# Two low parts moved to VectorE and a split residual in the cross attention of a decoder layer

## The chip, the cores and the metric

The kernel runs on 8 cores of one Trainium2 chip. Each core computes one batch element (128 tokens of width 512) by itself; no core talks to another. The metric is device time in microseconds of the slowest core.

## The reference, cut to what matters

Three blocks follow one another, each with a residual and a layer norm without scale or shift.

```python
x = layernorm(x + self_attention(x))                 # 32 heads of 16, 8 of keys and values, rotary, causal
x = layernorm(x + cross_attention(x, context))       # 32 heads of 128, 4 of keys and values
x = layernorm(x + ffn(x))                            # x @ base_w.T + base_b + a mixture of 8 low-rank experts, top 2
```

Cross attention is most of the work. Its keys and values are projections of the 128 rows of the context and of the 128 rows of x together (256 keys), its queries are `x @ Wq` with Wq of 512 x 4096, and its output is `out @ Wo` with Wo of 4096 x 512.

## The kernel before, in words

**Precision.** Large matrix products run in fp32r, one pass of TensorE. To keep fp32 accuracy an operand is split in a high part, which is its rounding to fp32r, and a low part, which is the operand minus its high part. A product of two such operands is three fp32r products: low by high, high by low, high by high. Where no split is worth it the kernel multiplies plain fp32.

**Weights.** The cross attention's weights come as 18 blocks of 512 x 512, each in four pieces of 128 x 512 (a piece is `(n, j)`): block 0 keys, block 1 values, then blocks of queries and of outputs mixed. Blocks 2, 3 and 4 are the queries of the first three groups of four heads, so block 4 is the third query block; from there outputs and queries alternate. SyncE brings a block from HBM into one of four buffers (`raw`) by one DMA, once GpSimd has made the low parts of the block that had the buffer (line 303). ScalarE makes the high parts (`weights_high`, line 755) in the order of the blocks, in portions written by hand between its other work; the high parts of blocks 0 and 1 are GpSimd's. GpSimd makes all 72 low parts, one subtraction each (line 359), in the order of the blocks, and does little else until it is through. It counts them in the semaphore `w_split`, on which SyncE and TensorE wait.

**Order of the work.** Every engine runs a list that is written out by hand. After self attention and its layer norm (`x1`), TensorE projects keys and values of the context (`cxh`, `cxl` are its two parts) and of `x1`, then the first two query blocks, and then goes through a loop of 16 steps, u = 0 to 15; a step serves two heads. In step u TensorE transposes the queries of a coming group (even steps), makes the scores of step u + 1 (`cross_scores`), transposes the probabilities of step u (`cross_transpose`), projects half of a coming query block, multiplies some heads' outputs by the output weights (`cross_outs`, as many as `OUT_HALVES[u]` says; one is three products), and weighs the values of step u (`cross_values`). All output products of all steps add up in one bank of PSUM, `XY`. The last step differs: two heads' outputs come before the transposes. After its values, the residual is added to `XY` by a plain fp32 product of `x1` with an identity matrix (line 724), and then come the last two heads. Then a layer norm and the ffn follow.

**Around TensorE.** In step u ScalarE makes the high part of the transposed probabilities (`xpth`), the exponentials of step u + 1 (line 853), and on odd steps brings a query block from PSUM (`qraw`); then come up to four high parts of weights, while there are any. VectorE splits the values' result of the step before (`xoh`, line 1122, and `xol`), takes the maximum of the scores of u + 1 (line 1101), makes the low part of the transposed probabilities (`xptl`), and normalizes the probabilities of u + 1 (`xp`, line 1110), for which TensorE's transposes of the next step wait. All of VectorE's larger low parts (helper `low`, line 966) read one operand from a bank of PSUM. At the start of cross attention VectorE makes the low parts of the values (`vl`) and keys (`kl`) of the context, of the keys of `x1`, and of the first queries (`xql`), and then the loop begins.

Of the kernel before, what the change touches and what calls it, by code (L numbers as in the profile page):

```python
# [18 lines left out]
F32R = mybir.dt.float32r  # L19
# [7 lines left out]
P = 128  # L27
# [47 lines left out]
RAWS, SPLITS = 4, 6  # L75
EARLY = 4
OUT_SLOTS = 4
OUT_HALVES = [0] + [2] * 6 + [1] * 5 + [3] * 3 + [2]


def decoder(nc, x, xt_in, context, sa_wq, sa_wkv, sa_wo, stream, lora, base_b, table, out):
    with ExitStack() as ctx:
# [28 lines left out]
        cx_raw = sbuf("cx_raw", [P, C, T])  # L111
        cxh = sbuf("cxh", [P, C, T], F32R)
        cxl = sbuf("cxl", [P, C, T], F32R)
        kraw = sbuf("kraw", [P, D])
        kh = sbuf("kh", [P, XG, KEYS], F32R)
        kl = sbuf("kl", [P, XG, KEYS], F32R)
# [63 lines left out]
        first_keys_in, first_values_in = sem("first_keys_in"), sem("first_values_in")  # L180
        bias_in, stored = sem("bias_in"), sem("stored")
        w_hi, w_hi_pool, w_split = sem("w_hi"), sem("w_hi_pool"), sem("w_split")
        xt_landed, k_ready, v_ready, q_ready = (sem(n) for n in ("xt_landed", "k_ready", "v_ready", "q_ready"))
        roped_k, roped_q, v_copied = sem("roped_k"), sem("roped_q"), sem("v_copied")
        kt_ready, kt_copied, qt_ready, qt_copied = (sem(n) for n in ("kt_ready", "kt_copied", "qt_ready", "qt_copied"))
# [11 lines left out]
        xs_done, xmax_set, xexp_done, xp_normed = (sem(n) for n in ("xs_done", "xmax_set", "xexp_done", "xp_normed"))  # L197
        xpt_ready, xpt_hi, xpt_split = sem("xpt_ready"), sem("xpt_hi"), sem("xpt_split")
        xo_ready, xo_hi, xo_split, xout_done = (sem(n) for n in ("xo_ready", "xo_hi", "xo_split", "xout_done"))
        x2_ready, x2t_ready = sem("x2_ready"), sem("x2t_ready")  # L200
        x2t_copied = [sem(f"x2t_copied{a}") for a in range(2)]
        base_skip, bias_set = sem("base_skip"), sem("bias_set")
# [64 lines left out]

        PIECES = [(n, j) for n in range(BASE) for j in range(C)]
        POOL_PIECES = [(n, j) for n in (XK, XV) for j in range(C)]
        ACT_PIECES = [piece for piece in PIECES if piece not in POOL_PIECES]  # L270

        def piece_no(n, j):
            return n * C + j + 1

        def HIGH_SET(n, j):

# [4 lines left out]
        @block.sync  # L281
        def _(sp):
            def query_weights(a, half):
                chunks = slice(half * C // 2, (half + 1) * C // 2)
                sp.dma_start(wq[:, a, chunks, :], sa_wq[a, :, chunks, :]).then_inc(wq_in[2 * a + half], 16)  # L285

            sp.dma_start(xt[:], xt_in).then_inc(xt_landed, 16)
            query_weights(0, 0)
            sp.dma_start(consts[:], table).then_inc(consts_in, 16)
            query_weights(0, 1)  # L290
            sp.dma_start(wkv[:, :, 0:KD], sa_wkv[:, :, 0:KD]).then_inc(wk_in, 16)

            sp.wait_ge(wq_in[0], 16)
            query_weights(1, 0)
            sp.wait_ge(wq_in[1], 16)
            query_weights(1, 1)
            sp.wait_ge(wk_in, 16)
            sp.dma_start(wkv[:, :, KD:2 * KD], sa_wkv[:, :, KD:2 * KD]).then_inc(wv_in, 16)
            sp.dma_start(cx_raw[:], context).then_inc(cx_in, 16)  # L299
            for n in range(NW):  # L300
                if n >= RAWS:

                    sp.wait_ge(w_split, C * (n - RAWS + 1))
                if n == LORA:
                    sp.dma_start(flat(raw[n % RAWS][:])[:, 0:D + C * AG], lora).then_inc(raw_in[n % RAWS], 16)
                elif n == XK:

                    sp.dma_start(raw[n][:, 0:C // 2, :], stream[n][:, 0:C // 2, :]).then_inc(first_keys_in, 16)
                    sp.dma_start(raw[n][:, C // 2:, :], stream[n][:, C // 2:, :]).then_inc(raw_in[n], 16)
                elif n == XV:  # L310

                    sp.dma_start(wo[:], sa_wo).then_inc(wo_in, 16)
                    sp.dma_start(raw[n][:, 0:C // 2, :], stream[n][:, 0:C // 2, :]).then_inc(first_values_in, 16)
                    sp.dma_start(raw[n][:, C // 2:, :], stream[n][:, C // 2:, :]).then_inc(raw_in[n], 16)
                else:
                    sp.dma_start(raw[n % RAWS][:], stream[n]).then_inc(raw_in[n % RAWS], 16)
                if n == BASE:

                    sp.wait_ge(proj_ready, 1)
                    for row in range(BIAS_ROWS):  # L320
                        sp.dma_start(bias[row:row + 1, :], base_b).then_inc(bias_in, 16)
            sp.wait_ge(left_set, 1)
            sp.dma_start(out[:, HALVES[0]], y[:, HALVES[0]]).then_inc(stored, 16)
            sp.wait_ge(stored, 32)

        @block.gpsimd
        def _(pool):
# [14 lines left out]
                pool.memset(onepad[:, part * HD:(part + 1) * HD], float(part == 1)).then_inc(made, 1)  # L342
            pool.memset(ones[:], 1.0).then_inc(made, 1)
            pool.memset(eps[:], EPS).then_inc(made, 1)


            pool.wait_ge(cx_in, 16)
            pool.tensor_copy(cxh[:], cx_raw[:]).then_inc(cx_hi, 1)  # L348
            pool.wait_ge(cx_hi, 1)
            pool.tensor_tensor(cxl[:], cx_raw[:], cxh[:].bitcast(F32), ALU.subtract).then_inc(cx_split, 1)  # L350
            for n, j in PIECES:
                if (n, j) in POOL_PIECES:
                    if j < C // 2:
                        pool.wait_ge(first_keys_in if n == XK else first_values_in, 16)
                    else:
                        pool.wait_ge(raw_in[n], 16)
                    pool.tensor_copy(piece(wh, n, j), piece(raw, n, j)).then_inc(w_hi_pool, 1)  # L357
                pool.wait_ge(*HIGH_SET(n, j))
                pool.tensor_tensor(piece(wl, n, j), piece(raw, n, j), piece(wh, n, j).bitcast(F32),  # L359
                                   ALU.subtract).then_inc(w_split, 1)  # L360
# [21 lines left out]
        def _(pe):  # L382
# [144 lines left out]
            def project_keys(src, chunks=range(C)):  # L527
                for c in chunks:
                    if src == 0:
                        if c == 0:  # L530

                            pe.wait_ge(exp_done, NS - 1)
                        pe.wait_ge(cx_split, 1)
                        pe.wait_ge(w_split, piece_no(XK, c))
                    else:
                        pe.wait_ge(x1_split, 2)
                    mm = run(KB[src][:], times_block(*((cxh, cxl), (xth, xtl))[src], XK, (c,)), c == 0, c == C - 1)
                    if c == C - 1:
                        mm.then_inc(k_done, 1)

            def project_values(src, chunks=range(C)):
                for c in chunks:
                    if src == 0:
                        if c == 0:

                            pe.wait_ge(at_copied, C)
                        pe.wait_ge(w_split, piece_no(XV, c))
                    elif c == 0:
                        pe.wait_ge(v_split, 1)
                    mm = run(VB[:], times_block(*((cxh, cxl), (xth, xtl))[src], XV, (c,)), c == 0, c == C - 1)  # L550
                    if c == C - 1:
                        mm.then_inc(v_done, 1)
# [15 lines left out]
            def project_queries(b, halves=(0, 1)):  # L568
                n = q_block(b)
                for half in halves:  # L570
                    pe.wait_ge(w_split, piece_no(n, 2 * half + 1))
                    if half == 0:
                        if b == 0:
                            pe.wait_ge(x1_split, 2)
# [49 lines left out]
            def cross_out(u, heads=(0, 1)):  # L624
# [1 line left out]
                n, slot = o_block(u // 2), u % OUT_SLOTS  # L626
                pe.wait_ge(xo_hi, u + 1)
                if u % 2 == 0:
                    pe.wait_ge(w_split, piece_no(n, C - 1))
                high, low = [], []  # L630
                for j in heads:
                    cols, h = slice(j * T, (j + 1) * T), 2 * (u % 2) + j
# [4 lines left out]
                mm = run(XY[:], low, False, (u, heads[-1]) == (NU - 1, 1))  # L637
                if heads[-1] == 1:
                    mm.then_inc(xout_done, 1)

            next_half = itertools.count()

# [63 lines left out]
            for u in range(NU):  # L706
                b = u // 2 + 2
                if u == 0:
                    cross_transpose(0)
                if u % 2 == 0 and b - 1 < QBLOCKS:  # L710
                    transpose_queries(b - 1)
                if 1 <= u < NU - 1:
                    cross_scores(u + 1)
                if u == NU - 1:
                    cross_outs(2)
                if u >= 1:
                    cross_transpose(u)
                if b < QBLOCKS:
                    project_queries(b, (u % 2,))
                cross_outs(OUT_HALVES[u])  # L720
                cross_values(u)
                if u == NU - 1:

                    pe.matmul(XY[:], ident[:], x1[:], start=False, stop=False, skip_group_check=True)  # L724
            cross_outs(2)


# [33 lines left out]
        def _(act):  # L761
# [158 lines left out]
            for u in range(NU):  # L920
# [8 lines left out]
                    cross_exp(u + 1)  # L929
                if u % 2 == 1 and b < QBLOCKS:  # L930
                    queries_copy(b)
                weights_high(2)
                weights_high(2)
            bring_table(ACT.Sqrt)
# [21 lines left out]
        def _(dve):  # L956
# [132 lines left out]
            def values_low(src):  # L1089
                dve.wait_ge(v_hi, src + 1)  # L1090
                low(vl[:, src], chunked(VB), vh[:, src]).then_inc(v_split, 1)

            def queries_low(b):
                dve.wait_ge(xq_hi, b + 1)
                low(xql[:, b % 2], chunked(XQT), xqh[:, b % 2]).then_inc(xq_split, 1)
# [60 lines left out]
            rows_low(X1B, x1_hi, x1_split)  # L1156
            values_low(0)
            keys_low(0)
            keys_low(1)
            queries_low(0)  # L1160
            cross_max(0)
# [6 lines left out]
            for u in range(1, NU):  # L1168
# [5 lines left out]
                cross_pt_low(u)  # L1174
                if u + 1 < NU:
                    cross_norm(u + 1)
            split_out(NU - 1)
            dve.wait_ge(xout_done, NU)
            centre(1, XY, x2_ready)
# [82 lines left out]
```

## Time and profile before

| | |
|---|---|
| time, median of 3 runs | 137.92 us (137.75 to 138.64) |
| the profiled execution's own time | 138.79 us |
| its span on the slowest core (core 3) | 137.0 us |
| spans of the 8 cores | 134.8 to 137.0 us |
| busy share of the span: TensorE, GpSimd, ScalarE, VectorE | 95%, 77%, 68%, 63% |

The profile shows the slowest core of one execution; rows of other cores come from the same execution. PE is TensorE, DVE VectorE, ACT ScalarE, POOL GpSimd, SP SyncE. A time is microseconds from the span's start. Matrix products overlap in their records: what one costs TensorE is the distance from its start to the next one's start, not its own length. A row with several instructions (x2, x4) has the time from the first start to the last end.

### The profile page before, as it was taken

The numbers are of one execution on the slowest core, as the hardware profiler recorded it, in microseconds if no ns is written. First come the engines' busy times: TensorE is split into PE (matmuls) and PEld (weight loads), VectorE is DVE, ScalarE is ACT, GpSimd is POOL, SyncE is SP. The second block draws the span as 40 slices with busy tenths as digits, with TensorE's granted clock in tenths as the row PEclk, the third lists the DMA queues.
The fourth block names the chain that finished last, engine by engine and source line by source line (L and its number), as shares of the span: only waits on it lengthen the run. The fifth ranks groups of instructions, "written<-read, shape, count | busy, mean of one in ns | idle before, by whom it ended". The sixth has DMA issues, their size and how long they took to land.

```text
span 137.0 us, 2501 instructions; the slowest of 8 cores (134.8 to 137.0 us)
## 1 busy us (share of the span) xinstructions
PE 129.7 (95%) x846; PEld 104.7 (76%) x846; DVE 86.3 (63%) x209; ACT 93.8 (68%) x228; POOL 106.0 (77%) x109
## 2 busy tenths in 40 slices
PE   7989999999999999999999999999999999999940
PEld 1856776657888888899899889998887888865820
DVE  0034978567322468877686686797768978437752
ACT  4002997846898999997987987997976444325251
POOL 7000499599999999999999999999999999940000
PEclk9999999999999999999999999999999999999999
DMA  3756999999358447547546536745837200000002
GB/s 116 150 200 144 286 300 194 389 306 347 136 211 304 110 203 306 165 163 285 184 155 277 227 117 270 258 127 232 294 124 253 107 0 0 0 5 0 0 0 77
DMA packets 5682, 24.06 MB, mean 176 GB/s; under 512 B 675, under 2 KB 1955, under 8 KB 3366
## 3 DMA queue, kind: packets, MB, share of 16 engines
q1 hardware_dynamic: 5526, 23.77, 51.5%
q8 instruction: 7, 0.11, 0.3%
q10 hardware_dynamic: 144, 0.13, 0.3%
q14 instruction: 5, 0.04, 0.1%
HBM read 23.64 MB, written 0.26 MB: 174 GB/s over the span
## 4 chain that ended last, share of the span: by engine, by line
POOL 49%; DMA 20%; PE 18%; SPq 3%; ACT 3%; DVE 3%; issue 2%
POOL wl L359 48%; DMA raw<-in_stream 15%; PE bank L394 11%; DMA wkv<-in_wkv 5%; PE bank L746 3%; PE bank L385 2%; POOL wh L357 2%; DVE stats L1035 1%; PE bank L739 1%; ACT wh L765 1%; ACT bank L853 1%; PE bank L752 1%; PE bank L724 1%; SPq L285 1%; SPq L299 0%
## 5 line engine op out<-in xcount | busy, mean ns | idle before, releaser
L359 POOL TENSOR_TENSOR wl<-raw,wh 128x512 fp32r<-128x512 f32 x72 | 90.3, 1316 | 0.6
L765 ACT ACTIVATE wh<-raw 128x512 fp32r<-128x512 f32 x64 | 35.6, 633 | 3.2 <-DMA raw<-in_stream 3.2
L765 ACT ACTIVATE xpth<-bank 128x512 fp32r<-128x512 f32 x16 | 9.6, 598 | 13.2 <-PE bank L385 13.1
L394 PE MATMUL bank<-wh,xtl 128*128 128x512 f32 x40 | 17.0, 426 | 0.0
L394 PE MATMUL bank<-wl,xth 128*128 128x512 f32 x40 | 15.7, 394 | 0.0
L394 PE MATMUL bank<-wh,xth 128*128 128x512 f32 x40 | 15.7, 393 | 0.0
L853 ACT ACTIVATE bank<-bank,xmax 128x256 f32<-128x256 f32 x32 | 14.4, 450 | 0.0
L1110 DVE TENSOR_SCALAR xp<-bank,xsum 128x256 f32<-128x256 f32 x32 | 14.0, 480 | 0.6
L966 DVE TENSOR_TENSOR xptl<-bank,xpth 128x512 fp32r<-128x512 f32 x16 | 11.0, 688 | 5.0 <-ACT xpth L765 4.9
L1101 DVE TENSOR_REDUCE xmax<-bank 128x2 f32<-128x512 f32 x16 | 11.0, 686 | 3.4 <-PE bank L394 3.4
L394 PE MATMUL bank<-wl,xoh 128*128 128x512 f32 x32 | 13.0, 408 | 0.0
L394 PE MATMUL bank<-wh,xoh 128*128 128x512 f32 x32 | 12.5, 391 | 0.0
L1122 DVE CAST xoh<-bank 128x256 fp32r<-128x256 f32 x16 | 6.8, 423 | 6.5 <-PE bank L394 6.5
L394 PE MATMUL bank<-wh,xol 128*128 128x512 f32 x32 | 10.5, 390 | 0.0
L348 POOL CAST cxh<-cx_raw 128x512 fp32r<-128x512 f32 x1 | 0.6, 610 | 12.2 <-DMA cx_raw<-in_context 12.2
L385 PE MATMUL bank<-ident,xp 128*128 128x128 f32 x64 | 9.7, 274 | 0.0
L394 PE MATMUL bank<-kh,xql 128*128 128x256 f32 x32 | 9.5, 297 | 0.0
L394 PE MATMUL bank<-kh,xqh 128*128 128x256 f32 x32 | 9.1, 283 | 0.0
L394 PE MATMUL bank<-kl,xqh 128*128 128x256 f32 x32 | 9.0, 283 | 0.0
L799 ACT ACTIVATE probs<-bank,smax 128x128 f32<-128x128 f32 x32 | 8.9, 380 | 0.0
L394 PEld LDWEIGHTS bank<-wh,xth 128*128 128x128 f32 x40 | 7.5, 188 | 1.8
L394 PEld LDWEIGHTS bank<-wl,xth 128*128 128x128 f32 x40 | 7.6, 189 | 1.1
(154 smaller groups left out, 287.6 us busy)
## 6 DMA issues: line engine op xcount, KB each, us to landing
raw<-in_stream SPq DMA_DIRECT2D x17, 1024.0 KB, 6.0
raw<-in_stream SPq DMA_DIRECT2D x4, 512.0 KB, 11.6
wq<-in_wq SPq DMA_DIRECT2D x4, 256.0 KB, 4.1
wo<-in_wo SPq DMA_DIRECT2D x1, 1024.0 KB, 11.2
raw<-in_lora SPq DMA_DIRECT2D x1, 528.0 KB, 4.5
wkv<-in_wkv SPq DMA_DIRECT2D x2, 256.0 KB, 5.7
xt<-in_xt SPq DMA_DIRECT2D x1, 256.0 KB, 3.1
cx_raw<-in_context SPq DMA_DIRECT2D x1, 256.0 KB, 6.1
```

Source lines behind the costliest of these rows:

```text
L357: pool.tensor_copy(piece(wh, n, j), piece(raw, n, j)).then_inc(w_hi_pool, 1)
L359: pool.tensor_tensor(piece(wl, n, j), piece(raw, n, j), piece(wh, n, j).bitcast(F32), ALU.subtract).then_inc(w_split, 1)
L385: last = pe.transpose(dst[:, j * P:(j + 1) * P], s, ident[:])
L394: mm = pe.matmul(o, l, r, start=(first and i == 0), stop=(last and i == len(ops) - 1), skip_group_check=True)
L746: pe.matmul(FFB[a][:, 0:D // 2], x2t[:, c, :], base_rows(c)[:, HALVES[a]], start=(c == 0), stop=False, skip_group_check=True)
L765: return act.activation(o, i, ACT.Copy, scale=scale)
L799: last = act.activation(probs[:, g % 2, i, :], SC[g % len(SC)][:, i * T:(i + 1) * T], ACT.Exp, bias=smax[:, g % len(SC), i:i + 1])
L853: last = act.activation(s, s, ACT.Exp, bias=xmax[:, u % 2, j:j + 1], accum_out=xsum[:, u % 2, 0, j:j + 1])
L966: return dve.tensor_tensor(o, whole, high.bitcast(F32), ALU.subtract)
L1101: dve.tensor_reduce(xmax[:, u % 2, :], XS[u % 2][:, :].rearrange("p (j k) -> p j k", j=2), AX_X, ALU.max, negate=True).then_inc(xmax_set, 1)
L1110: last = dve.tensor_scalar(xp[:, u % 2, j, :], XS[u % 2][:, j * KEYS:(j + 1) * KEYS], xsum[:, u % 2, 1, j:j + 1], None, ALU.mult)
L1122: dve.tensor_copy(xoh[:, u % OUT_SLOTS], XO[:, 0:2 * T]).then_inc(xo_hi, 1)
```

## The change

VectorE makes the low parts of pieces 2 and 3 of block 4, between the low parts of the context's keys and of the keys of `x1`; GpSimd makes the other 70. SyncE waits for both makers before it refills the buffer. GpSimd makes an fp32r identity once, at its start. In step 12 ScalarE rounds `x1` into `cxh`, and VectorE subtracts that from `x1` into `cxl` (the context's parts are not read any more by then). After the values of step 15, TensorE adds the residual by two fp32r products of the identity with these two parts, in place of the fp32 product. In the last step the transposes now come ahead of the output products, and one of the three heads that came before the values now comes after the residual.

```diff
-OUT_HALVES = [0] + [2] * 6 + [1] * 5 + [3] * 3 + [2]
+OUT_HALVES = [0] + [2] * 6 + [1] * 5 + [3] * 3 + [1]
+X1_STEP = NU - 4
...
+        DVE_LOW = [(EARLY, j) for j in range(C // 2, C)]
+        POOL_LOW = [piece for piece in PIECES if piece not in DVE_LOW]
...
-        def piece_no(n, j):
-            return n * C + j + 1
+        def LOW_SET(n, j):
+
+            if (n, j) in DVE_LOW:
+                return w_split_dve, DVE_LOW.index((n, j)) + 1
+            return w_split, POOL_LOW.index((n, j)) + 1
...
-                    sp.wait_ge(w_split, C * (n - RAWS + 1))
+                    sp.wait_ge(*LOW_SET(n - RAWS, C // 2 - 1))
+                    sp.wait_ge(*LOW_SET(n - RAWS, C - 1))
...
+            pool.tensor_copy(identr[:], ident[:]).then_inc(identr_set, 1)
...
-            for n, j in PIECES:
+            for n, j in POOL_LOW:
...
+            def add_x1():
+
+                pe.wait_ge(identr_set, 1)
+                pe.wait_ge(x1p_split, 1)
+                run(XY[:], [(identr[:], flat(part[:])) for part in (cxl, cxh)], False, False)
...
+                if u >= 1:
+                    cross_transpose(u)
                 if u == NU - 1:
                     cross_outs(2)
-                if u >= 1:
-                    cross_transpose(u)
                 if b < QBLOCKS:
                     project_queries(b, (u % 2,))
                 cross_outs(OUT_HALVES[u])
                 cross_values(u)
                 if u == NU - 1:
-
-                    pe.matmul(XY[:], ident[:], x1[:], start=False, stop=False, skip_group_check=True)
+                    add_x1()
+                    cross_outs(1)
             cross_outs(2)
...
+                if u == X1_STEP:
+
+                    act.wait_ge(v_done, 1)
+                    copy(flat(cxh[:]), x1[:]).then_inc(x1p_hi, 1)
                 weights_high(2)
                 weights_high(2)
...
+            def weights_low():
+
+                for n, j in DVE_LOW:
+                    dve.wait_ge(*HIGH_SET(n, j))
+                    low(piece(wl, n, j), piece(raw, n, j), piece(wh, n, j)).then_inc(w_split_dve, 1)
...
             keys_low(0)
+            weights_low()
             keys_low(1)
...
                 if u + 1 < NU:
                     cross_norm(u + 1)
+                if u == X1_STEP:
+                    dve.wait_ge(x1p_hi, 1)
+                    low(flat(cxl[:]), x1[:], flat(cxh[:])).then_inc(x1p_split, 1)
```

TensorE's waits on `w_split` by `piece_no` become waits on what `LOW_SET` gives for the same piece.

## Rows read from the trace of the kernel before

**Rows 1.** The spans of the cores, with TensorE's mean granted clock.

```profile
core 3: 137.0 us, clock 0.998
core 4: 136.3 us, clock 0.991
```

**Rows 2.** The page's chain that ended last, shares by engine.

```profile
POOL 49%; DMA 20%; PE 18%; SPq 3%; ACT 3%; DVE 3%; issue 2%
```

**Rows 3.** Core 3 by stretches: us, then busy us of each engine, clock, DMA.

```profile
60.00:70.00 10.00, 10.00 (x66) 9.01 (x65) 7.22 (x16) 8.37 (x21) 10.00 (x9) 1.00 0.60 211
```

**Rows 4.** Waits of TensorE on core 3: us in total, times, longest.

```profile
PE bank L385 <- ACT qraw L765: 0.2, 1, 0.2
```

**Rows 5.** Core 3's chain in order of time: start, us, what.

```profile
32.86 61.37 POOL wl L359 x49
...
94.25 6.03 DMA raw<-in_stream
...
120.86 0.86 PE bank L724 x2
121.72 1.40 PE bank L394 x6
```

**Rows 6.** TensorE's timeline on core 3: start, us, engine, line, what.

```profile
30.68 0.80 PE L394 MATMUL bank<-wh,cxl 128*128 128x512 f32 x1
...
46.73 0.28 PE L394 MATMUL bank<-kh,xql 128*128 128x256 f32 x1
...
113.53 0.60 PE L385 MATMUL bank<-ident,xp 128*128 128x128 f32 x4
...
116.05 0.28 PE L394 MATMUL bank<-xpth,vl 128*128 128x256 f32 x1
...
116.76 0.40 PE L394 MATMUL bank<-wl,xoh 128*128 128x512 f32 x1
...
120.70 1.02 PE L724 MATMUL bank<-x,ident 128*128 128x512 f32 x2
```

**Rows 7.** TensorE's timeline on core 4, same columns.

```profile
30.80 0.79 PE L394 MATMUL bank<-wh,cxl 128*128 128x512 f32 x1
...
120.04 1.02 PE L724 MATMUL bank<-x,ident 128*128 128x512 f32 x2
```

**Rows 8.** ScalarE's timeline on core 3; in brackets idle time before and its releaser.

```profile
41.79 1.15 ACT L765 ACTIVATE wh<-raw 128x512 fp32r<-128x512 f32 x2
...
100.30 2.19 ACT L765 ACTIVATE wh<-raw 128x512 fp32r<-128x512 f32 x4 [0.94 <-DMA raw<-in_stream]
...
107.58 0.22 ACT L853 ACTIVATION_READ_ACCUMULATOR bank<-bank,xmax 128x1 f32 x1
110.22 0.60 ACT L765 ACTIVATE xpth<-bank 128x512 fp32r<-128x512 f32 x1 [2.43 <-PE bank L385]
110.72 0.45 ACT L853 ACTIVATE bank<-bank,xmax 128x256 f32<-128x256 f32 x1
```

**Rows 9.** VectorE's timeline on core 3, same columns.

```profile
44.40 0.69 DVE L966 TENSOR_TENSOR kl<-bank,kh 128x512 fp32r<-128x512 f32 x1 [2.26 <-ACT kh L765]
45.48 0.69 DVE L966 TENSOR_TENSOR xql<-bank,xqh 128x512 fp32r<-128x512 f32 x1 [0.38 <-ACT xqh L765]
...
108.03 0.88 DVE L1110 TENSOR_SCALAR xp<-bank,xsum 128x256 f32<-128x256 f32 x2
109.07 0.42 DVE L1122 CAST xoh<-bank 128x256 fp32r<-128x256 f32 x1 [0.16 <-PE bank L394]
...
109.87 0.68 DVE L1101 TENSOR_REDUCE xmax<-bank 128x2 f32<-128x512 f32 x1
...
111.97 0.88 DVE L1110 TENSOR_SCALAR xp<-bank,xsum 128x256 f32<-128x256 f32 x2
...
115.92 0.88 DVE L1110 TENSOR_SCALAR xp<-bank,xsum 128x256 f32<-128x256 f32 x2
```

**Rows 10.** Groups by form: the subtraction on GpSimd: busy, mean ns, idle before.

```profile
L350 POOL TENSOR_TENSOR cxl<-cx_raw,cxh 128x512 fp32r<-128x512 f32 x1 | 1.3, 1269 | 0.1
```

More of the change, by code:

```diff
@@ L113, in decoder @@
         cxl = sbuf("cxl", [P, C, T], F32R)
+        identr = sbuf("identr", [P, P], F32R)
         kraw = sbuf("kraw", [P, D])
@@ L182, in decoder @@
         w_hi, w_hi_pool, w_split = sem("w_hi"), sem("w_hi_pool"), sem("w_split")
+        w_split_dve = sem("w_split_dve")
         xt_landed, k_ready, v_ready, q_ready = (sem(n) for n in ("xt_landed", "k_ready", "v_ready", "q_ready"))
@@ L199, in decoder @@
         xo_ready, xo_hi, xo_split, xout_done = (sem(n) for n in ("xo_ready", "xo_hi", "xo_split", "xout_done"))
+        identr_set, x1p_hi, x1p_split = sem("identr_set"), sem("x1p_hi"), sem("x1p_split")
         x2_ready, x2t_ready = sem("x2_ready"), sem("x2t_ready")
@@ L533, in project_keys @@
                         pe.wait_ge(cx_split, 1)
-                        pe.wait_ge(w_split, piece_no(XK, c))
+                        pe.wait_ge(*LOW_SET(XK, c))
                     else:
@@ L546, in project_values @@
                             pe.wait_ge(at_copied, C)
-                        pe.wait_ge(w_split, piece_no(XV, c))
+                        pe.wait_ge(*LOW_SET(XV, c))
                     elif c == 0:
@@ L570, in project_queries @@
                 for half in halves:
-                    pe.wait_ge(w_split, piece_no(n, 2 * half + 1))
+                    pe.wait_ge(*LOW_SET(n, 2 * half + 1))
                     if half == 0:
@@ L628, in cross_out @@
                 if u % 2 == 0:
-                    pe.wait_ge(w_split, piece_no(n, C - 1))
+                    pe.wait_ge(*LOW_SET(n, C - 1))
                 high, low = [], []
```

## The prediction

> **What bounds the kernel now.** I began with the spans of the cores: the profiled core 3 is the slowest with 137.0 us, core 4 has 136.3 [rows 1]. Core 3's execution took 138.79 us, 1.79 more than its span, against a median of 137.92 for the runs; so I work in differences within the profile and carry them to the median at the end.
>
> The page's chain gives GpSimd 49% of the span and TensorE 18% [rows 2], which reads as if GpSimd were the bound. The other views say otherwise. In the middle of cross attention TensorE and GpSimd are both busy for 10.00 of 10.00 us [rows 3], and the list of TensorE's waits holds nothing that comes from GpSimd; its one wait in cross attention as a whole product is 0.2 us for a query copy of ScalarE [rows 4]. The chain in order of time shows how GpSimd comes into it: 49 subtractions back to back, 61.37 us, so 1.25 us each, then a DMA of 6.03 us that its end had let start [rows 5], then ScalarE, which had stood idle 0.94 us for that DMA [rows 8]. GpSimd therefore acts late, through the refill of a weight buffer, and only where it is behind.
>
> What that costs I read from TensorE on two cores. From the first product of the context's keys to the residual product, core 3 takes 120.70 - 30.68 = 90.02 us [rows 6] and core 4 takes 120.04 - 30.80 = 89.24 us [rows 7]. Both do the same products. Core 3's extra 0.78 us is what late weights cost it; core 4 loses nothing to them and is limited by TensorE's own pace. So there are two kinds of core: those that GpSimd holds up, and those that only TensorE's work holds up. The slowest core of the profile is of the first kind, but the next one, 0.7 us behind, is of the second.
>
> **The change part by part.**
>
> *The residual.* TensorE is without gaps here, so what its list loses, every core gains. The fp32 product takes 0.86 us; the six fp32r products behind it take 1.40, or 0.233 each [rows 5]. Two of these cost 0.47: a gain of 0.39 on every core. The covers change too: the last two heads wait for VectorE's split of the last values, a cast of 0.42 us like the one at 109.07 [rows 9], which the 0.86 us hid. Behind the change two products and one head's three stand there, 5 x 0.233 = 1.17 us, so nothing shows.
>
> *The order of the last step.* The transposes of step 15 now come straight behind the values of step 14, at 116.76 instead of after six products [rows 6]. They need the normalized probabilities, which VectorE has at 115.92 + 0.88 = 116.80 [rows 9]. TensorE comes 0.04 us too early; with the signal I put a loss of 0.1 on every core. The work between transposes and values grows from six products to nine, so ScalarE's and VectorE's parts of these probabilities are not late.
>
> *The parts of x1 in step 12.* ScalarE's copy costs it about 0.55 us (2.19 for four [rows 8]); it has 2.43 us of nothing to do from 107.8 [rows 8], so this is free. VectorE's subtraction is not. It stands behind the normalization that ends at 108.03 + 0.88 = 108.91, and ahead of the cast that begins at 109.07 [rows 9]; behind that cast are queued the split's low part, the maximum for step 14, and through it ScalarE's exponentials and the normalization for step 14, for which TensorE waits at 113.53. How long is this lap? From the cast's start to the end of the maximum 110.55 - 109.07 = 1.48; from the start of the exponentials at 110.72 [rows 8] to the end of the normalization at 111.97 + 0.88 = 112.85 another 2.13; with two signals 3.68. TensorE's own lap is 116.76 - 113.53 = 3.23. So the transposes of step 14 are late as soon as the cast starts after 113.53 - 3.68 = 109.85, which a subtraction that starts at 108.9 reaches if it takes more than about 0.95 us; and a late lap is followed by a second one, since 3.68 is more than 3.23.
>
> The trace holds no large subtraction of VectorE with both operands in SBUF: those of 0.69 us read a bank of PSUM [rows 9]. That is the low bound. GpSimd's same subtraction, both operands in SBUF, takes 1.27 [rows 10]. The high bound is 0.69 behind one whole subtraction of GpSimd that it has to let pass, 0.69 + 1.25 = 1.94. I take 1.27, the row with the same operands and the same operation. Then the cast starts at about 110.15, the transposes of step 14 at 113.83 instead of 113.53 (0.30 lost), the next cast at 113.75, and the transposes of step 15 at 117.43 where TensorE would be ready at 113.83 + 3.23 = 117.06 (0.37 lost). That is 0.67, in which the 0.1 above is contained. At 0.69 the loss stays at 0.1; at 1.94 the cast starts at 110.8 and the two laps lose 0.95 + 0.37 = 1.32.
>
> *Two low parts on VectorE.* ScalarE has the first of the high parts at about 42.4 and the second at 42.94 [rows 8]. VectorE is idle until 44.40, then makes the keys' low part and the queries', 45.48 to 46.17, for which TensorE's first scores wait at 46.73 [rows 9, 6]. At 0.69 each both fit in front of 44.40. At 1.27 each they end at 44.94, the keys at about 45.55, the queries at 46.2: still 0.5 us ahead of TensorE. At 1.94 each they end at 46.28 and the queries at 47.6, which costs TensorE 0.87. I take nothing.
>
> *What GpSimd is spared.* Two subtractions of 1.25: from block 5 on all refills start 2.5 us earlier, 1.1 if VectorE's two hold GpSimd up for 0.69 each. Either covers the 0.94 us for which ScalarE stood idle, so cores of the first kind get back 0.78, and cores of the second kind nothing. The last low part ends earlier as well, which nobody waits for. The identity's copy falls into GpSimd's wait for the context at the start. SyncE's second wait per block costs a refill only if VectorE's parts come last, and at 1.27 they are done at 44.9, ahead of GpSimd's for the same block.
>
> **A rule that speaks against the change.** The trace of before has GpSimd subtract without a gap from 32.86 on, and all of VectorE's 0.69 us rows in that time take one operand from a bank [rows 5, 9]. The Trainium skill, "SBUF — State Buffer", section "Who interferes with whom", says that a VectorE instruction with two SBUF inputs contends with a GpSimd instruction that reads SBUF, and that whichever starts first blocks the other for its whole length. By that rule all three moved subtractions would wait for a running subtraction of GpSimd, and the sum would move to the high bounds, some 139 us. No row of before can show it.
>
> **The sum.** Each core: -0.39 + 0.67 = +0.28. Core 4 goes from 136.3 to 136.6, core 3 from 137.0 - 0.78 + 0.28 to 136.5. The slowest core loses 137.0 - 136.6 = 0.4 us. If the median run is like the profile it goes to 137.5; if its slowest core is of the second kind (it is 0.87 faster than the profiled execution, which speaks for that), it goes to 138.2. Between them: 137.8 us, no change that can be told.
>
> **The rivals.**
>
> *VectorE's subtraction costs 0.69 also from SBUF.* For it: the engine, the operation and the number of elements are those of the rows at 44.40 and 45.48 [rows 9]. Against it: the operands are not. Then each core has -0.39 + 0.1 = -0.29, core 4 comes to 136.0 and core 3 to 135.9: 1.0 us less than before, or 0.29 if no core was held up. About 137.3.
>
> *The subtractions wait for GpSimd.* One mechanism: VectorE's subtraction of x1, queued at 108.9, gets its operands only when a running subtraction of GpSimd ends, up to 1.25 us later. It decides once the subtraction ends after about 109.9; the full wait costs 0.95 + 0.37 us in steps 14 and 15, and the same mechanism at the first queries up to 0.87. Net at most 1.32 + 0.87 - 0.39 = 1.8 us on a core. Core 4 would come to 138.1, 1.1 above the old maximum: 139.0 us; with mean waits on all cores it would be about 138.2, but the slowest of eight cores counts. The rule of the Trainium skill named above is this mechanism. For it: GpSimd never pauses in either place. Against it: nothing in the trace, only that the phase would have to be bad in both places.
>
> *Late weights are the whole matter.* If on the chip that is timed the refills come later than here, the 2.5 us spared are worth more than 0.78: up to 2.5, for a time of 135.5 to 136.5. Against it: the time is that of the slowest core, so every slow core would have to be held up that long, and core 4 was not held up at all.
>
> *The change does nothing for GpSimd.* If VectorE's two subtractions each stop GpSimd for as long as they take, 1.1 of the 2.5 us is left; the 0.78 would still come back, so this alone moves nothing, and it is contained in the forecast's chance.
>
> **How the numbers follow.** My forecast, 137.8 with its own range 137.3 to 138.4: 0.45. The cheap subtraction, 137.3: 0.25. The waiting subtraction, 139.0: 0.2. Late weights as the whole: 0.1. A measurement of this kernel can tell about 1% from no change, here 1.4 us. Faster by more than that (under 136.5) has 0.14 (all of the third rival and a little of the first, on a chip where the slowest core is held up for longer). Slower by more than that (over 139.3) takes the full wait in both places on a core that was not held up: 0.12. The rest, 0.74, is no change. The range, 136.8 to 139.0, has the cheap case with core 3's gain as its low end and the waiting subtraction as its high end.
>
> **What would show it.** Right: two products of 0.23 us each where one of 0.86 stood; VectorE's subtraction of x1 longer than 0.95 us, and short waits of TensorE for `xp` at the transposes of steps 14 and 15 that add up to about 0.7; a stage on core 3 and core 4 that takes the same time, about 89.5; no idle ScalarE before the last blocks' high parts. Wrong: the subtraction at 0.69 (first rival); waits of more than 1 us for `xp`, or TensorE waiting for `xql` or `kl` at the first scores (second rival); cores' stages shorter by more than a microsecond (third). The forecast as a whole is wrong if the time leaves 136.8 to 139.0.

## The result and the profile after

The changed kernel takes 143.66 us (median of 4 runs, 143.37 to 144.5) beside 137.99 for the kernel before (4 runs): a ratio of 1.0403, interval 1.0367 to 1.0439, so 5.7 us slower. The forecast was 137.8 with a range from 136.8 to 139.0. It is wrong. In some executions the cores of one die get a lower clock and take longer; ratios leave these out.

The profiled execution took 143.42 us. Two rows of the spans of its cores, the slowest and one with a shorter stall; those of before are in [rows 1]:

```profile
core 1: 141.6 us, clock 0.980
...
core 5: 138.7 us, clock 0.987
```

The page of the changed kernel, core 1: the engines' shares of the chain that ended last, and the granted clock by slices (in the page its 40 slices of 3.5 us). GpSimd, which had 49% of the chain [rows 2], is gone from it, although it turns out to be the cause: no semaphore ties VectorE to it at this place, so the chain can't name it. The clock falls below 9 tenths near the end and only there.

```profile
PEclk9999999999999999999999999999999977999996
...
PE 79%; DVE 11%; DMA 4%; ACT 2%; issue 1%; SPq 1%; DVEq 0%
```

The list of TensorE's and ScalarE's waits on core 1 (us in total, times, longest). In [rows 4] the one wait for a part of cross attention was 0.2 us.

```profile
PE bank L405 <- DVE xol L987: 3.7, 1, 3.7
...
ACT bank L870 <- DVE xmax L1128: 5.6, 1, 5.6
```

TensorE waits 3.7 us for the low part of the last step's outputs (`xol`) that VectorE makes, and ScalarE 5.6 us for a maximum of VectorE's. VectorE's timeline on core 1 (start, us, line, what) shows what stands ahead of both:

```profile
42.41 2.89 DVE L987 TENSOR_TENSOR wl<-raw,wh 128x512 fp32r<-128x512 f32 x2 [0.31 <-ACT wh L782]
45.22 0.68 DVE L987 TENSOR_TENSOR kl<-bank,kh 128x512 fp32r<-128x512 f32 x1
45.82 0.67 DVE L987 TENSOR_TENSOR xql<-bank,xqh 128x512 fp32r<-128x512 f32 x1
...
107.19 0.88 DVE L1137 TENSOR_SCALAR xp<-bank,xsum 128x256 f32<-128x256 f32 x2
107.98 6.22 DVE L987 TENSOR_TENSOR cxl<-x,cxh 128x512 fp32r<-128x512 f32 x1
114.13 0.41 DVE L1149 CAST xoh<-bank 128x256 fp32r<-128x256 f32 x1
...
114.57 0.42 DVE L987 TENSOR_TENSOR xol<-bank,xoh 128x256 fp32r<-128x256 f32 x1
114.91 0.68 DVE L1128 TENSOR_REDUCE xmax<-bank 128x2 f32<-128x512 f32 x1
...
115.51 0.68 DVE L987 TENSOR_TENSOR xptl<-bank,xpth 128x512 fp32r<-128x512 f32 x1
...
116.89 0.88 DVE L1137 TENSOR_SCALAR xp<-bank,xsum 128x256 f32<-128x256 f32 x2
```

The subtraction of x1 (the program keeps its result in `cxl`) takes 6.22 us. The cast, the low part and the maximum stand behind it. VectorE's subtractions of the same size that read a bank, also while GpSimd runs, still take 0.67 to 0.68. On cores 0 to 7 the subtraction of x1 takes 5.22, 6.22, 4.86, 4.14, 4.09, 3.05, 3.73 and 5.38 us. GpSimd's timeline on core 1, same columns, shows where it ends:

```profile
98.93 12.63 POOL L370 TENSOR_TENSOR wl<-raw,wh 128x512 fp32r<-128x512 f32 x10
111.43 1.77 POOL L376 TENSOR_TENSOR raw<-raw,ident 128x128 f32<-128x128 f32 x4
113.05 0.60 POOL L381 CAST bias_hi<-bias 3x512 fp32r<-3x512 f32 x1
113.62 0.63 POOL L382 TENSOR_TENSOR kept<-ident 3x1 f32<-3x1 f32 x1
```

The four additions of an identity (`raw<-raw,ident`, called skip additions below) and the bias instructions are what GpSimd has left to do for the ffn. VectorE was passed over by some three weight subtractions, the four skip additions and a cast. With 0.68 for itself it ran from about 113.5, when GpSimd's list was almost at its end, and GpSimd's next instruction, three elements large, took 0.63 us. On cores 3 to 6 it got in at the first skip addition, on cores 0, 2 and 7 at the bias cast.

Where the time went I read from TensorE's timeline on core 1, from the first product of the context's keys to the first warm-up product behind the last output product; this stretch is called the stage below. In the kernel before it is 91.54 to 91.60 us on six cores and 92.35 and 92.31 on cores 3 and 6; after, it is 94.08 to 97.03, on core 1 97.03.

```profile
30.64 0.80 PE L405 MATMUL bank<-wh,cxl 128*128 128x512 f32 x1
...
107.32 0.28 PE L405 MATMUL bank<-xpth,vl 128*128 128x256 f32 x1
...
108.75 0.60 PE L396 MATMUL bank<-ident,xp 128*128 128x128 f32 x4
109.11 0.48 PE L405 MATMUL bank<-wl,xoh 128*128 128x512 f32 x1
...
115.14 0.36 PE L405 MATMUL bank<-xpth,vl 128*128 128x256 f32 x1 [3.71 <-DVE xol L987]
...
116.24 0.80 PE L405 MATMUL bank<-xptl,vh 128*128 128x256 f32 x2
...
118.12 0.95 PE L396 MATMUL bank<-ident,xp 128*128 128x128 f32 x4
118.82 0.47 PE L405 MATMUL bank<-wl,xoh 128*128 128x512 f32 x1
...
121.78 0.66 PE L396 MATMUL bank<-ident,xp 128*128 128x128 f32 x4
...
125.06 0.40 PE L405 MATMUL bank<-cxl,identr 128*128 128x512 f32 x1
125.29 0.40 PE L405 MATMUL bank<-cxh,identr 128*128 128x512 f32 x1
125.53 0.39 PE L405 MATMUL bank<-wl,xoh 128*128 128x512 f32 x1
```

The same core by stretches (us, then busy us of PE, PEld, DVE, ACT, POOL, the granted clock, DMA):

```profile
111.20:115.10 3.90, 0.23 (x2) 0.00 (x0) 3.87 (x4) 0.00 (x0) 3.82 (x8) 1.00 0.00 0
115.10:119.00 3.90, 3.72 (x17) 3.45 (x18) 3.34 (x8) 1.02 (x4) 3.74 (x4) 0.56 0.00 0
```

First TensorE stands for 3.87 us: its next product would have started at 111.27 and starts at 115.14. Then the rest of the lap is slow too: from the step's first value product to the next output product it takes 118.82 - 115.14 = 3.68 us, where the step before took 109.11 - 107.32 = 1.79. That is 1.89 more, and two things stand behind it. One is the clock: in the stretch behind the stall the granted clock is 0.56, near the lower of its two levels (1.2 of 2.4 GHz). The other is VectorE, whose later results are also queued behind the subtraction: the low part of the probabilities ends at 115.51 + 0.68 = 116.19, for the product at 116.24, and the normalized probabilities at 116.89 + 0.88 = 117.77, for the transposes. At the full clock TensorE would have stood for both. An estimate: transposes at 117.82, one signal of 0.05 behind VectorE, and 0.36 for the transposes as in the step before put the output product at 118.18, which is 1.25 of the 1.89 without any change of the clock. By this estimate the clock adds the other 0.64.

The transposes of step 15 come some 0.15 late, and the residual gives 0.39 back. 3.87 + 1.89 + 0.15 - 0.39 = 5.52; core 1's stage grew by 97.03 - 91.54 = 5.49.

### The profile page after: what moved, and what is told of

The parts are those of the page before. It is cut to its first block, busy times and chain, and to the rows that moved or that the text cites. A ratio compares the mean times of both kernels' runs of the same rounds, so it can differ in the third digit from the quotient of the medians.

```text
span 141.6 us, 2522 instructions; the slowest of 8 cores (138.4 to 141.6 us)
## 1 busy us (share of the span) xinstructions
PE 130.3 (92%) x846; PEld 105.6 (75%) x846; DVE 95.0 (67%) x212; ACT 94.2 (67%) x229; POOL 105.0 (74%) x108
## 4 chain that ended last, share of the span: by engine, by line
PE 79%; DVE 11%; DMA 4%; ACT 2%; issue 1%; SPq 1%; DVEq 0%
PE bank L405 52%; PE bank L396 12%; DVE cxl L987 4%; DMA wq<-in_wq 4%; PE bank L505 3%; PE bank L763 2%; PE bank L483 2%; PE bank L427 2%; PE bank L532 2%; DVE stats L1056 1%; PE bank L472 1%; PE bank L756 1%; ACT bank L870 1%; DVE share_of L1047 1%; PE bank L444 1%
## 5 line engine op out<-in xcount | busy, mean ns | idle before, releaser
L370 POOL TENSOR_TENSOR wl<-raw,wh 128x512 fp32r<-128x512 f32 x70 | 88.7, 1334 | 0.6
L405 PE MATMUL bank<-xpth,vl 128*128 128x256 f32 x32 | 8.5, 287 | 3.7 <-DVE xol L987 3.7
L405 PEld LDWEIGHTS bank<-xpth,vl 128*128 128x128 f32 x32 | 6.1, 190 | 4.7 <-issue 4.1
```

The source lines that it names most:

```text
L405: mm = pe.matmul(o, l, r, start=(first and i == 0), stop=(last and i == len(ops) - 1), skip_group_check=True)
```

## The experiments

Ratios are to the kernel before on the same chip, with 95% intervals. The diffs are against the changed kernel, and `...` stands where lines are left out; `low` is VectorE's subtraction of a high part.

**One part alone.** The two weight parts on VectorE without anything of x1, and the last step as in the kernel before:

```diff
-                    add_x1()
-                    cross_outs(1)
+                    pe.matmul(XY[:], ident[:], x1[:], start=False, stop=False, skip_group_check=True)
...
-                if u == X1_STEP:
-                    dve.wait_ge(x1p_hi, 1)
-                    low(flat(cxl[:]), x1[:], flat(cxh[:])).then_inc(x1p_split, 1)
```

> The two low parts of block 4 on VectorE alone; residual and last step as in the kernel before. If the x1 subtraction of step 12 is what made the changed kernel slow (theory), this one has none of it: VectorE's two subtractions take 1.2 to 2.3 us each as in the changed kernel's trace, TensorE loses 0 to 0.4 us at its first scores, and cores that waited for late weights get 0.8 back: 137.2 to 138.3 us. If the start matters too (rival), it is slower than before by over 1%.

Measured: 138.47 us, 1.0029 (1.0013 to 1.0046), 0.2 above the expected range. The stage is 91.54 to 91.86, on core 3 92.55, where TensorE waits for the queries' low part. That core's first weight part took 3.31 us, VectorE's row first, GpSimd's behind:

```profile
42.10 3.31 DVE L982 TENSOR_TENSOR wl<-raw,wh 128x512 fp32r<-128x512 f32 x1 [0.31 <-ACT wh L781]
...
41.06 3.81 POOL L370 TENSOR_TENSOR wl<-raw,wh 128x512 fp32r<-128x512 f32 x3
45.70 1.46 POOL L370 TENSOR_TENSOR wl<-raw,wh 128x512 fp32r<-128x512 f32 x1 [0.83 <-ACT wh L781]
```

It got in at 44.9, when GpSimd had to wait for a high part of ScalarE. This part of the change is not what costs 5.7 us. The other alone:

```diff
-        DVE_LOW = [(EARLY, j) for j in range(C // 2, C)]
+        DVE_LOW = []
```

> The residual's two parts and the new last step alone; GpSimd makes all 72 low parts again, so its stream ends 2.5 us later against TensorE. Theory that VectorE's x1 subtraction of step 12 stays out until GpSimd's run of subtractions is over: it takes 2 to 2.5 us longer than in the changed kernel, 5.5 to 8.5 us by core, and the time is 145 to 147 us. Rival that it waits for one instruction of GpSimd, or for something that has nothing to do with GpSimd: 3 to 6 us as in the changed kernel and 143 to 144 us, or less.

Measured: 144.47 us, 1.0454 (1.0422 to 1.0486). Now GpSimd has two subtractions more to do, and the one of x1 takes 4.26 to 8.84 us, on seven of eight cores longer than in the change, as GpSimd's run ends later. The mean over the cores is 6.1 us against 4.6, so 1.5 more where 2 to 2.5 were expected, and the time lies between the two expectations. Core 2, VectorE and then GpSimd:

```profile
107.55 8.84 DVE L987 TENSOR_TENSOR cxl<-x,cxh 128x512 fp32r<-128x512 f32 x1
...
98.68 15.09 POOL L370 TENSOR_TENSOR wl<-raw,wh 128x512 fp32r<-128x512 f32 x12
113.61 1.79 POOL L376 TENSOR_TENSOR raw<-raw,ident 128x128 f32<-128x128 f32 x4
...
115.81 0.63 POOL L382 TENSOR_TENSOR kept<-ident 3x1 f32<-3x1 f32 x1
```

**The same subtraction elsewhere.** On GpSimd, behind its last weights, with all else as in the change:

```diff
+            pool.wait_ge(x1p_hi, 1)
+            pool.tensor_tensor(flat(cxl[:]), x1[:], flat(cxh[:]).bitcast(F32), ALU.subtract).then_inc(x1p_split, 1)
             pool.wait_ge(raw_in[BASE % RAWS], raw_count(BASE))
...
-                if u == X1_STEP:
-                    dve.wait_ge(x1p_hi, 1)
-                    low(flat(cxl[:]), x1[:], flat(cxh[:])).then_inc(x1p_split, 1)
```

> As the changed kernel, but GpSimd subtracts x1's parts itself behind its last weights; VectorE does not. Theory (VectorE's wait is the whole loss): no long wait of TensorE in steps 13 to 15; residual 0.39 us shorter, transposes of step 15 about 0.1 late: 136.8 to 137.8 us. Rival (the two products, or ScalarE's copy, cost time themselves): above 139.

Measured: 137.94 us, 0.9979 (0.9964 to 0.9995), 0.1 above the expected range; the stage is 91.26 to 91.94. With one instruction moved to another engine the loss is gone.

At the start, on VectorE behind the low part of the first queries, and no longer in step 12:

```diff
             queries_high(0)
+            act.wait_ge(v_done, 1)
+            copy(flat(cxh[:]), x1[:]).then_inc(x1p_hi, 1)
...
             queries_low(0)
+            dve.wait_ge(x1p_hi, 1)
+            low(flat(cxl[:]), x1[:], flat(cxh[:])).then_inc(x1p_split, 1)
```

> As the changed kernel, but x1's two parts are made at the start, VectorE's subtraction behind the first queries' low part, where GpSimd's run of subtractions goes on for 60 us more. Theory of a wait to the end of GpSimd's run: the subtraction takes tens of us and the time is far above 150. Rival of a wait for one instruction of GpSimd: 0.7 to 1.9 us, TensorE loses at most 0.5 at the first scores, and the time is 137 to 138.3 us. If the late wait comes from x1 as an operand and not from the place, the subtraction is 3 us or more here too.

Measured: 138.52 us, 1.0022 (0.9997 to 1.0047); the subtraction takes 0.67 to 0.68 us on all eight cores. The same operands in the same buffers cost what those from a bank cost, so it is not their place that makes the instruction long. The theory that VectorE always waits for the end of GpSimd's run fails here: some 60 us of that run are still to come. On cores 3 and 7 GpSimd was waiting for ScalarE at that time. On the other six its run went on without a gap; there the instruction came up just as one of GpSimd's subtractions ended and got in at once, and GpSimd's next one took 1.79 to 1.85 us. Core 3, VectorE and then GpSimd:

```profile
46.18 0.68 DVE L985 TENSOR_TENSOR cxl<-x,cxh 128x512 fp32r<-128x512 f32 x1
...
44.47 1.76 POOL L370 TENSOR_TENSOR wl<-raw,wh 128x512 fp32r<-128x512 f32 x1
46.62 1.40 POOL L370 TENSOR_TENSOR wl<-raw,wh 128x512 fp32r<-128x512 f32 x1 [0.38 <-ACT wh L782]
```

**GpSimd made to pause.** The change as it is, but GpSimd waits for the subtraction of x1 before one of the last block's pieces:

```diff
             for n, j in POOL_LOW:
+                if (n, j) == (BASE - 1, 1):
+                    pool.wait_ge(x1p_split, 1)
```

> The changed kernel with one wait more: GpSimd starts its subtraction of piece 1 of the last block only when VectorE's x1 subtraction is done. Theory that VectorE is kept out by GpSimd's run: it gets in as soon as GpSimd's running instruction ends, so its subtraction takes 0.7 to 1.9 us instead of 3.05 to 6.22, TensorE's waits in steps 13 to 15 fall to 0 to 0.9 us, and the time to 137.5 to 138.8 us. Rival that the subtraction is slow by itself, whatever GpSimd does: it stays at 3 us or more, GpSimd stands idle for it, and the time stays near 143.7.

Measured: 138.37 us, 1.0002 (0.9974 to 1.003). In its old place the subtraction takes 0.68 us on six cores and 1.63 on cores 0 and 1, where it had to let a last instruction of GpSimd end. Core 2, VectorE and then GpSimd:

```profile
107.60 0.68 DVE L989 TENSOR_TENSOR cxl<-x,cxh 128x512 fp32r<-128x512 f32 x1
...
103.05 3.78 POOL L372 TENSOR_TENSOR wl<-raw,wh 128x512 fp32r<-128x512 f32 x3
108.36 3.80 POOL L372 TENSOR_TENSOR wl<-raw,wh 128x512 fp32r<-128x512 f32 x3 [1.53 <-DVE cxl L989]
```

This is the closest test: a wait added to GpSimd, with all else as in the change, takes the loss away.

**Other operands in the same place.** x1 on GpSimd; VectorE takes its two weight parts from the last block and makes them in step 12, and TensorE waits for both makers of a block:

```diff
-        DVE_LOW = [(EARLY, j) for j in range(C // 2, C)]
+        DVE_LOW = [(BASE - 1, j) for j in range(C // 2, C)]
...
                 if u == X1_STEP:
-                    dve.wait_ge(x1p_hi, 1)
-                    low(flat(cxl[:]), x1[:], flat(cxh[:])).then_inc(x1p_split, 1)
+                    weights_low()
```

> GpSimd subtracts x1's parts; VectorE makes two low parts of weights, but in step 12 (pieces 2 and 3 of the last block) and not at the start. If the long wait belongs to the place in step 12, where nothing makes GpSimd pause, the first of the two takes 2.5 us or more and TensorE waits for it in step 13, with a time above 140 us. If it belongs to x1's operands, the two take 1.2 to 1.9 us each as at the start, and the time is 138 to 139.5 us.

Measured: 144.37 us, 1.044 (1.04 to 1.0479). The two together take 3.65 to 6.60 us: the first 2.79 to 5.58, the second, right behind it, 0.94 to 1.09. Core 0, VectorE and then GpSimd:

```profile
108.09 5.93 DVE L991 TENSOR_TENSOR wl<-raw,wh 128x512 fp32r<-128x512 f32 x2
...
103.84 6.29 POOL L370 TENSOR_TENSOR wl<-raw,wh 128x512 fp32r<-128x512 f32 x5
110.09 1.29 POOL L374 TENSOR_TENSOR cxl<-x,cxh 128x512 fp32r<-128x512 f32 x1
```

So it is nothing about x1: what counts is two operands in SBUF while GpSimd runs.

**A longer run of GpSimd.** The copy and the subtraction in step 4, `X1_STEP = 4`:

> The changed kernel with x1's two parts made in step 4 instead of 12; GpSimd's run of subtractions has some 40 us to go there, and DMAs and ScalarE's high parts go on beside it. Theory that VectorE gets in only where GpSimd's run has a gap: the subtraction lasts until TensorE's stall has stopped ScalarE's high parts and GpSimd has nothing ready, 8 us or more, and the time is above 146 us. Rival that it is only the last stretch, without DMAs, that keeps VectorE out: 0.7 to 1.9 us as at the start, and 138 to 139 us.

Measured: 147.68 and 153.1 us, no ratio. The subtraction takes 8.39 to 9.28 us on all eight cores, and on all eight GpSimd ended the wait by standing idle for ScalarE. Core 6, VectorE and then GpSimd:

```profile
73.41 9.28 DVE L987 TENSOR_TENSOR cxl<-x,cxh 128x512 fp32r<-128x512 f32 x1
...
59.68 22.45 POOL L370 TENSOR_TENSOR wl<-raw,wh 128x512 fp32r<-128x512 f32 x18
86.21 5.00 POOL L370 TENSOR_TENSOR wl<-raw,wh 128x512 fp32r<-128x512 f32 x4 [4.08 <-ACT wh L782]
```

VectorE's stall stalls TensorE and ScalarE, ScalarE's high parts are what GpSimd works on, and only their lack lets VectorE in.

**VectorE idle before.** At the start VectorE comes out of a pause and gets in after one instruction of GpSimd. To see whether that is why, ScalarE copies x1 in 16 strips, so that VectorE has to wait for it:

```diff
-                    copy(flat(cxh[:]), x1[:]).then_inc(x1p_hi, 1)
+                    for i in range(16):
+                        cols = slice(32 * i, 32 * (i + 1))
+                        part = copy(flat(cxh[:])[:, cols], x1[:, cols])
+                    part.then_inc(x1p_hi, 1)
```

> The changed kernel, but ScalarE copies x1 in step 12 in 16 strips of 32 columns, so that VectorE stands idle some 0.5 us for it before its x1 subtraction, as it does at the start before the first low part of weights. If such a pause of VectorE is why it gets in at GpSimd's next instruction at the start, the subtraction takes 0.7 to 1.9 us here and the time is 138 to 139.5. If the place in GpSimd's run decides, it takes 2.5 to 6 us as in the changed kernel and the time is 143 to 145.

Measured: 143.81 and 150.05 us, no ratio; the subtraction takes 2.42 to 5.95 us. Core 3 idles 0.83 us first and its subtraction takes 5.73 all the same, so a pause of VectorE's own isn't the reason:

```profile
108.42 5.73 DVE L990 TENSOR_TENSOR cxl<-x,cxh 128x512 fp32r<-128x512 f32 x1 [0.83 <-ACT cxh L782]
```

**A version that gains.** x1 on GpSimd and no weight parts on VectorE (the edit above with `DVE_LOW = []`):

> The new residual and last step with GpSimd subtracting x1's parts, and all 72 low parts of weights on GpSimd: nothing with two SBUF operands on VectorE. Every core is 0.29 us shorter from the context's keys to the last output product (91.26 against 91.55), held-up cores stay held up by up to 0.8: 137.4 to 137.8 us. If GpSimd's later end matters (rival), TensorE waits for x1's low part ahead of the residual and the time is 138.5 or more.

Measured: 137.94 us, 0.9976 (0.9957 to 0.9995), 0.1 above the expected range; the stage is 91.24 to 91.31 as expected, on core 2 91.59, where weights come late. Both parts of the change, x1 on GpSimd, and a wait of GpSimd for VectorE's two weight parts at the start:

```diff
+                if (n, j) == (EARLY, 0):
+                    pool.wait_ge(w_split_dve, len(DVE_LOW))
```

> As the kernel with x1 on GpSimd and two low parts on VectorE, but GpSimd waits for these two before its first piece of block 4. VectorE's two take 0.62 each (or 1.9 at most for the first, if GpSimd is in an instruction), no core's TensorE waits for the first queries' low part, GpSimd is still relieved of 1.2 us, so no core is held up late: the stage is 91.3 us on every core and the time 136.9 to 137.5 us, the shortest of all. If the pause costs GpSimd more than it gains (rival), ScalarE waits for refills late and the time is 137.8 or more.

> The kernel with GpSimd's pause at the start once more, beside the one with the other order of the last step: stage 91.25 us on nearly every core and a time 0.2 to 0.5% under the kernel before.

Measured: 137.78 us, 0.9971 (0.9954 to 0.9987), and on a second chip 137.97, 0.998 (0.9962 to 0.9999). The stage is 91.22 to 91.33 on all cores, as expected, but the first time is 0.3 above the range that went with it. VectorE and then GpSimd on core 2 of the first: both weight parts in 1.29 us, where the change takes 2.63 to 3.58.

```profile
42.49 1.29 DVE L992 TENSOR_TENSOR wl<-raw,wh 128x512 fp32r<-128x512 f32 x2 [0.32 <-ACT wh L787]
...
43.86 1.29 POOL L372 TENSOR_TENSOR wl<-raw,wh 128x512 fp32r<-128x512 f32 x1 [1.35 <-DVE wl L992]
```

The same with the last step's order half undone, one head's products ahead of the transposes and one behind:

```diff
+                if u == NU - 1:
+                    cross_outs(1)
                 if u >= 1:
                     cross_transpose(u)
                 if u == NU - 1:
-                    cross_outs(2)
+                    cross_outs(1)
```

> As the kernel with GpSimd's pause at the start, but in the last step one head's three products stand ahead of the transposes and two heads' behind. The transposes then don't come ahead of VectorE's probabilities: 0.14 us less on every core (stage 91.1 against 91.25), nothing else. If ScalarE's and VectorE's parts of the probabilities come late for the values (rival), the stage is 91.3 or more.

Measured: 137.59 us, 0.9967 (0.9949 to 0.9985), the stage 91.17 to 91.20: 0.07 less than without, where 0.14 were expected. It has the lowest median of the versions, 0.3% under the kernel before, but their intervals overlap.

## Why the prediction was wrong

**The step that failed** is the price of VectorE's subtraction in step 12: "The high bound is 0.69 behind one whole subtraction of GpSimd that it has to let pass, 0.69 + 1.25 = 1.94". The value taken was 1.27, the bound 1.94; measured are 3.05 to 6.22 us. The second rival named the mechanism and its place, but with the same bound ("up to 1.25 us later"), so it stopped at 139.0. Neither counted that VectorE is passed over at the end of one instruction after another for as long as GpSimd's run lasts. From [rows 5], 49 subtractions back to back, an upper bound that holds could be read: the rest of the run.

The Trainium skill, "SBUF — State Buffer", section "Who interferes with whom", has whichever starts first block the other for its whole length. The runs agree that the two exclude each other: 0.68 us where GpSimd pauses. Read as the prediction read it, the rule has VectorE wait for one instruction at most; the subtraction took up to 9.28 us, with six or seven of GpSimd's ahead of it. The measurement decides.

**What the prediction made of a long subtraction** was right in the main. On core 1 the cast starts at 114.13, and the prediction's lap of 3.68 puts the transposes of step 14 at 117.81; VectorE had their probabilities at 117.77. Without the stall they would have come at 111.27 + 1.43 = 112.70. The difference of 5.11, a second lap's 0.45 and the residual's -0.39 make 5.17 of the measured 5.49. **A term that was left out** is the clock. TensorE was costed at full speed behind its stall, and it got 0.56 there. By this sum and the estimate above that is some 0.3 to 0.6 us; no run takes the clock by itself.

**The first weight parts** were put at nothing, with 1.94 each as the bound. In the seven kernels that make them at the start without a pause of GpSimd for them, 51 of 56 first parts took 0.71 to 1.89 us, and the other five 2.04 to 3.60, over the bound. TensorE came to its first scores 0 to 0.7 us late, and 0.7 to 1.3 where the first part took over 3 us.

**Late weights.** Core 3 of the kernel before did lose its 0.78 us to them: it falls behind core 4 between 100.69 and 104.43, up to its wait for `qraw` [rows 4]. Core 6's stage is as long for another reason, a wait for the layer norm's result at 34.35. With GpSimd spared and VectorE not in the way, no core of 24 is held up by weights, with a stage of 91.22 to 91.33 in two profiles of one kernel and 91.17 to 91.20 in that of the other order; without the sparing it was one of eight in the kernel before and one of eight, by 0.3, in the one with x1 alone on GpSimd. So few cores don't decide how much the sparing is worth. The median of the runs gains 0.2 to 0.3%, 0.3 to 0.5 us, which is about what the cores gain that were not held up.

**The residual** was right: 125.06, 125.29, 125.53 on core 1, two products of 0.23 us for one of 0.86 [rows 5], a gain of 0.39.

**The order of the last step** was put at 0.1, which is about what it costs without the long stall. Core 2 of the version that gains, VectorE's last normalization, then TensorE:

```profile
115.16 0.88 DVE L1142 TENSOR_SCALAR xp<-bank,xsum 128x256 f32<-128x256 f32 x2
```

```profile
115.76 0.40 PE L410 MATMUL bank<-xptl,vh 128*128 128x256 f32 x2
116.09 0.66 PE L401 MATMUL bank<-ident,xp 128*128 128x128 f32 x4
```

The products, 0.12 us apart, make way at 116.00, and the transposes start at 116.09, when the normalization has ended: 0.09. The stages agree: on cores that nothing held up, before and after this version, 91.57 - 91.27 = 0.30, which is 0.39 - 0.09.

**What the changed profile was to show.** Waits of more than 1 us for `xp` were to speak for the second rival. The long wait came, but at the values, which wait for `xol`: the low part is queued ahead of the maximum, and both stand behind the subtraction.

## What to carry to other kernels

An instruction of VectorE with both operands in SBUF, beside a GpSimd that runs without a pause, can wait for all that is left of GpSimd's run, not only for one of its instructions; and what is queued behind it decides what that costs. Place it where a semaphore makes GpSimd pause, make GpSimd wait for it, or give it to GpSimd. Behind a stall of TensorE, count the lower clock too, and take from it what TensorE would have waited anyway.

## What was not expected of the hardware

That VectorE can be kept out for six or seven instructions of GpSimd in a row: 8.39 to 9.28 us on eight of eight cores in step 4. At the start it mostly got in as soon as GpSimd's running instruction ended (51 of 56), although GpSimd's run went on there too; in steps 4 and 12 of the kernels above it got in on no core before the run of weight subtractions ended or stood still. VectorE's own pause isn't the reason, and what is stays open. Once in, VectorE's next such subtraction right behind waited for one instruction of GpSimd at most, at the start (1.76 to 1.78 us, or 0.68 where GpSimd stood) and in step 12 (0.94 to 1.09). And GpSimd pays as well: in the experiment with x1 at the start, its subtraction at 44.47, begun while VectorE's second weight part ran to 45.06, took 1.76 us instead of about 1.3, and the three-element addition of the change 0.63 instead of 0.18 in the kernel before.
